# A fused vision tower on one core: weighted sums carried further, biased key pairs dealt, and a first group of two items

## What was changed

The order of the items is rewritten on all engines. Item 8 is scored ahead after item 7 and not after item 0, so that two items, 0 and 1, stand ahead of the spreading of the maxima. Its second scoring keeps place 4; its weighted sum, the first of a tile, moves from behind place 5 to behind place 7. The weighted sums of items 6 and 11 move into the next tile, where 7 and 12 already were; the latter move behind the second scoring of item 8. ScalarE takes the first stored exponential before it keeps item 2. A table PAIR_OF deals key pairs 0 to 3, where the bias can vary, to items 0, 2, 4 and 6. For a new image the values are turned in the order v2, v0, v1, v3, earlier than before.

```diff
-            AHEAD_ORDER = (0, 8, 1, 2, 9, 3, 10, 4, 5, 6, 7, 11, 12)
-            WEIGHTED_ORDER = (8, 0, 1, 2, 3, 9, 4, 5, 10, 6, 11, 7, 12)
-            SCORE_ORDER = (0, 8, 1, 2, -8, 9, 3, -9, 10, 4, -10, 5, 6, -11, 7, 11, -12, 12)
+            AHEAD_ORDER = (0, 1, 2, 9, 3, 10, 4, 5, 6, 7, 8, 11, 12)
+            WEIGHTED_ORDER = (8, 0, 1, 2, 3, 9, 4, 10, 5, 6, 11, 7, 12)
+            SCORE_ORDER = (0, 1, 2, 9, -8, 3, -9, 10, 4, -10, 5, 6, -11, 7, 8, 11, -12, 12)
+            PAIR_OF = (0, 4, 1, 5, 2, 6, 3, 7, 8, 9, 10, 11, 12)
...
                     for U in range(UNITS):
                         ahead(U + 1, 0, 0)
-                        ahead(U + 1, 8, 1)
-                        ahead(U + 1, 1, 2)
+                        ahead(U + 1, 1, 1)
                         spread_maxima(U)
+                        if U:
+                            weighted(U - 1, 6)
+                            weighted(U - 1, 11)
+                        if new_image(U):
+                            value_side(U // QT, 2, side(U, "v2"), X)
+                        ahead(U + 1, 2, 2)
+                        ahead(U + 1, 9, 3)
+                        again(U, 8, 4)
+                        if new_image(U):
+                            value_side(U // QT, 0, side(U, "v0"), X)
                         if U:
                             weighted(U - 1, 7)
                             weighted(U - 1, 12)
                         if new_image(U):
-                            value_side(U // QT, 2, side(U, "v2"), X)
-                        ahead(U + 1, 2, 3)
-                        again(U, 8, 4)
-                        ahead(U + 1, 9, 5)
-                        if new_image(U):
-                            value_side(U // QT, 0, side(U, "v0"), X)
-                        weighted(U, 8)
-                        ahead(U + 1, 3, 6)
-                        again(U, 9, 7)
-                        ahead(U + 1, 10, 8)
+                            value_side(U // QT, 1, side(U, "v1"), X)
+                        ahead(U + 1, 3, 5)
+                        again(U, 9, 6)
+                        ahead(U + 1, 10, 7)
                         if U + 2 < UNITS:
                             query_side(U + 2, side(U, "queries"), X)
+                        weighted(U, 8)
                         weighted(U, 0)
                         weighted(U, 1)
...
                         weighted(U, 9)
                         weighted(U, 4)
-                        weighted(U, 5)
+                        ahead(U + 1, 8, 14)
                         ahead(U + 1, 11, 15)
                         again(U, 12, 16)
                         ahead(U + 1, 12, 17)
                         weighted(U, 10)
-                        weighted(U, 6)
-                        weighted(U, 11)
+                        weighted(U, 5)
                         turn_maxima(U + 1)
+                    weighted(UNITS - 1, 6)
+                    weighted(UNITS - 1, 11)
...
                     for U in range(UNITS):
                         keep_scores(U + 1, 0, 0)
                         spread_out(U)
-                        keep_scores(U + 1, 1, 2)
-                        keep_scores(U + 1, 2, 3)
+                        keep_scores(U + 1, 1, 1)
+                        stored_exponentials(U, 0)
+                        keep_scores(U + 1, 2, 2)
                         exponentials(U, 8, 4)
-                        stored_exponentials(U, 0)
                         stored_exponentials(U, 1)
-                        keep_scores(U + 1, 3, 6)
-                        exponentials(U, 9, 7)
                         stored_exponentials(U, 2)
+                        keep_scores(U + 1, 3, 5)
+                        exponentials(U, 9, 6)
                         stored_exponentials(U, 3)
...
                     for U in range(UNITS):
                         widen_maxima(U)
                         maxima(U + 1, 0, 0)
-                        maxima(U + 1, 8, 1)
+                        maxima(U + 1, 1, 1)
                         lower_queries(U)
-                        maxima(U + 1, 1, 2)
...
+                        maxima(U + 1, 2, 2)
...
+                        maxima(U + 1, 9, 3)
                         if U:
                             evacuate(U - 1)
...
+                        maxima(U + 1, 8, 14)
                         maxima(U + 1, 11, 15)
                         maxima(U + 1, 12, 17)
                         join_maxima(U + 1)
```

More of the change, by code:

```diff
@@ L1106, in biased @@
                 b, q = divmod(U, QT)
-                return b * LATE + sum(late_keys(x) for x in range(q)) + min(2 * k, late_keys(q))
+                return b * LATE + sum(late_keys(x) for x in range(q)) + min(2 * PAIR_OF[k], late_keys(q))
             def scored_ahead(U, k):
@@ L1142, in sides @@
             def sides(U):
-                return (["spread"] + ["v2", "v0"] * new_image(U) + ["queries"] * (U + 2 < UNITS) + ["v1", "v3"] * new_image(U)
+                return (["spread"] + ["v2", "v0", "v1"] * new_image(U) + ["queries"] * (U + 2 < UNITS) + ["v3"] * new_image(U)
                         + ["turn"] * (U + 1 < UNITS))
@@ L1169, in scores @@
                             if k < 12:
-                                last = e.matmul(M[:, half, 0:HALF], keys(b)[at, 128 * (2 * k + half):128 * (2 * k + half + 1)],
+                                last = e.matmul(M[:, half, 0:HALF], keys(b)[at, 128 * (2 * PAIR_OF[k] + half):128 * (2 * PAIR_OF[k] + half + 1)],
                                                 qp[at, U % 3], start=True, stop=True)
@@ L1224, in weighted @@
                                 e.wait_ge(on["side_taken"].sem, on["side_taken"].at(6))
-                        if new_image(U) and k in (8, 0, 4, 12):
-                            e.wait_ge(on["side_taken"].sem, on["side_taken"].at(side(U, {8: "v2", 0: "v0", 4: "v1", 12: "v3"}[k]) + 1))
+                        if new_image(U) and k in (8, 0, 1, 12):
+                            e.wait_ge(on["side_taken"].sem, on["side_taken"].at(side(U, {8: "v2", 0: "v0", 1: "v1", 12: "v3"}[k]) + 1))
                         if k < STORED:
@@ L1234, in weighted @@
                             if k < 12:
-                                last = e.matmul(O[C * half:C * half + C, 0:HALF], vst[:, 2 * k + half], E[:, half],
+                                last = e.matmul(O[C * half:C * half + C, 0:HALF], vst[:, 2 * PAIR_OF[k] + half], E[:, half],
                                                 start=k == 8, stop=False)
@@ L1244, in _ @@
                     ahead(0, 0, 0)
-                    ahead(0, 8, 1)
-                    ahead(0, 1, 2)
-                    ahead(0, 2, 3)
+                    ahead(0, 1, 1)
+                    ahead(0, 2, 2)
+                    ahead(0, 9, 3)
                     for i in range(2):
                         value_side(0, i, i + 1, (X, O)[i])
[L1250 to L1253, removed]
+                    ahead(0, 3, 5)
+                    ahead(0, 10, 7)
+                    ahead(0, 4, 8)
+                    ahead(0, 5, 10)
                     for i in range(2, 4):
                         value_side(0, i, i + 1, (X, O)[i % 2])
-                    ahead(0, 5, 11)
-                    ahead(0, 6, 12)
-                    ahead(0, 7, 14)
+                    ahead(0, 6, 11)
+                    ahead(0, 7, 13)
+                    ahead(0, 8, 14)
                     ahead(0, 11, 15)
@@ L1285, in _ @@
                         if new_image(U):
[L1286 to L1289, removed]
+                            value_side(U // QT, 3, side(U, "v3"), X)
+                        ahead(U + 1, 4, 8)
+                        again(U, 10, 9)
+                        ahead(U + 1, 5, 10)
                         weighted(U, 2)
                         weighted(U, 3)
[L1292 to L1296, removed]
+                        ahead(U + 1, 6, 11)
+                        again(U, 11, 12)
+                        ahead(U + 1, 7, 13)
                         weighted(U, 9)
                         weighted(U, 4)
-                        weighted(U, 5)
+                        ahead(U + 1, 8, 14)
                         ahead(U + 1, 11, 15)
@@ L1326, in keep_scores @@
                             e.wait_ge(on["scored_ahead"].sem, on["scored_ahead"].at(scored_ahead(U, k)))
-                            if 2 * k + 1 < late_keys(U % QT):
+                            if 2 * PAIR_OF[k] + 1 < late_keys(U % QT):
                                 e.wait_ge(on["scores_biased"].sem, on["scores_biased"].at(biased(U, k) + 1))
@@ L1354, in spread_out @@
                         e.copy(spread[:], X[:, 0:HALF]).then_inc(on["maxima_spread"].sem, 1)
-                    for k, place in ((0, 0), (1, 2), (2, 3), (3, 6), (4, 9), (5, 11), (6, 12), (7, 14)):
+                    for k, place in ((0, 0), (1, 1), (2, 2), (3, 5), (4, 8), (5, 10), (6, 11), (7, 13)):
                         keep_scores(0, k, place)
@@ L1360, in _ @@
```

(61 more changed lines are left out.)

## The computation

```python
h = _layernorm(x, ln1_g, ln1_b)
q, k, v = jnp.split(h @ qkv_w + qkv_b, 3, axis=-1)
coords = jnp.arange(N)                              # N = 3136
rel_idx = coords[None, :] - coords[:, None] + (N - 1)
rel_bias = bias_table[rel_idx]                      # a table of 1023; out of range reads its last value
attn = jnp.einsum('bnc,bmc->bnm', q, k) + rel_bias
attn = jax.nn.softmax(attn, axis=-1) * scale
out = jnp.einsum('bnm,bmc->bnc', attn, v)
out = _layernorm(out @ proj_w + proj_b, ln2_g, ln2_b)
```

## Baseline

| what | value |
|---|---|
| median of 3 runs | 2407.26 us (2405.42 to 2408.92) |
| profiled execution: time / span | 2413.52 us / 2411.7 us |
| TensorE (PE) busy | 2020.0 us, 84% of the span |
| VectorE, ScalarE, GpSimd busy | 1703.2, 1399.3, 1312.6 us |
| mean granted clock of TensorE | 0.931 |
| GpSimd's subtraction of the spread maxima, L1319 | 224 of 2087 ns |
| exponential of a kept item on ScalarE, L1338 | 224 of 971 ns |
| exponential of an item scored again, L1346 | ends most of the weighted sums' waits |

### One profiled run, no edit

One profiled execution on the slowest core, in us unless ns is written; L12 is line 12 of the kernel. 1 busy time (PEld: TensorE's weight loads), 2 busy tenths in 40 slices (PEclk: granted clock), 3 DMA queues, 4 the chain that ended last, 5 costly groups with the idle time before them and its releaser, 6 DMA issues. The chain is left out here.

```text
span 2411.7 us, 43972 instructions
## 1 busy us (share of the span) xinstructions
PE 2020.0 (84%) x15732; PEld 971.5 (40%) x15732; DVE 1703.2 (71%) x3403; ACT 1399.3 (58%) x2323; POOL 1312.6 (54%) x678
## 2 busy tenths in 40 slices
PE   3249999987489996796699899989989997899997
PEld 0034555533345553343333343334334333444443
DVE  4568999965779997776656666666666664677874
ACT  1146676755456764466466566666666655565664
POOL 4746666623466665423455555555545655365655
PEclk9999999989589997897699899999999998899999
DMA  1000000000000000000200000000000000000000
GB/s 26 4 0 2 0 0 0 0 4 5 0 2 0 0 0 0 5 1 14 54 1 1 1 1 1 1 1 1 1 1 1 1 1 14 1 13 9 13 9 16
DMA packets 8629, 12.07 MB, mean 5 GB/s; under 512 B 4071, under 2 KB 6172, under 8 KB 8252
## 3 DMA queue, kind: packets, MB, share of 16 engines
q1 hardware_dynamic: 8508, 10.48, 1.7%
HBM read 4.05 MB, written 3.21 MB: 3 GB/s over the span
## 5 line engine op out<-in xcount | busy, mean ns | idle before, releaser
L1319 POOL TENSOR_TENSOR store<-store,spread 128x896 f32<-128x896 f32 x224 | 459.2, 2087 | 376.2 <-ACT spread L1354 363.4
L547 POOL TENSOR_TENSOR kbd<-ksb,heads 64x3136 f32<-64x3136 f32 x70 | 387.5, 5535 | 224.1 <-ACT ksb L634 224.1
L1416 DVE TENSOR_TENSOR running<-bank,running 128x448 f32<-128x448 f32 x392 | 235.5, 622 | 137.8 <-PE bank L1170 85.0
L246 POOL TENSOR_TENSOR stat<-stat,neghalf 112x8 f32<-112x8 f32 x98 | 164.3, 1676 | 251.3 <-DVE stat L227 247.2
L1332 ACT COPY store<-bank 128x448 f32<-128x448 f32 x224 | 121.3, 542 | 214.7 <-PE bank L1170 152.6
L584 PE MATMUL bank<-kbd,qwin 113*64 113x392 f32 x1072 | 227.5, 530 | 0.5
L1170 PE MATMUL bank<-qp,kno 64*128 64x448 f32 x896 | 209.6, 587 | 14.8 <-ACT store L1334 9.4
L1170 PE MATMUL bank<-qp,kno_late 64*128 64x448 f32 x896 | 204.8, 576 | 11.1 <-ACT store L1334 7.2
L693 DVE TENSOR_REDUCE mx<-bank 128x8 f32<-128x392 f32 x268 | 149.9, 559 | 85.0 <-PE bank L584 84.6
L1338 ACT ACTIVATE store<-store 128x896 f32<-128x896 f32 x224 | 206.8, 971 | 3.8 <-POOL store L1319 3.8
L1235 PE MATMUL bank<-store,vst 128*64 128x448 f32 x896 | 196.9, 549 | 1.0 <-ACT store L1338 0.8
(11 more groups left out here) (187 smaller groups left out, 3827.0 us busy)
## 6 DMA issues: line engine op xcount, KB each, us to landing
out<-xr SPq DMA_DIRECT2D x28, 112.0 KB
kno<-kno SPq DMA_DIRECT2D x2, 784.0 KB, 7.3
kno_late<-kno_late SPq DMA_DIRECT2D x2, 784.0 KB, 7.2
px<-in_x SPq DMA_DIRECT2D x4, 196.0 KB
ew<-in_ew SPq DMA_DIRECT2D x3, 256.0 KB, 3.7
biasT<-in_ext SPq DMA_DIRECT2D x1, 704.0 KB
qwin<-in_ident SPq DMA_DIRECT2D x32, 9.4 KB
w<-in_w SPq DMA_DIRECT2D x6, 64.0 KB, 2.2
```

The lines of the kernel that those rows point to most:

```text
L246: e.tensor_tensor(stat[:, 1, :], stat[:, 2, :], neghalf[:], ALU.pow).then_inc(on["rstd_ready"].sem, 1)
L547: e.tensor_tensor(kbd[0:C, k], ksb[:, :, 0:WN].unsqueeze(2).broadcast_to([C, NW, NH, WN]), heads[:].unsqueeze(1).unsqueeze(3).broadcast_to ...
L1319: e.tensor_tensor(kept(U, k), kept(U, k), spread[:].unsqueeze(1).broadcast_to([128, 2, HALF]), ALU.add).then_inc(on["stored_shifted"].sem, 1)
L1416: last = e.tensor_tensor(running[:, half], M[:, half, 0:HALF], running[:, half], ALU.max)
```

## A guess before measuring

TensorE was taken to bound the attention loop, busy 755.9 of 826.0 us. About 54 us of waits won, less 9 for the join, plus 9 from the clock, made 54 us: 2353 us, range 2330 to 2390.

## Timing with the edit

Faster: a run takes 1.8% less time than it did.

The kernel after takes 2366.03 us (median of 4 runs, 2360.11 to 2368.80), the kernel before 2408.09 us beside it (4 runs, 2405.42 to 2409.62). The ratio is 0.9823, with a 95% interval of 0.9800 to 0.9846: 42.1 us faster. The two profiled executions lie further apart than that, 2413.52 and 2360.11 us, since that of before is slower than all four of these runs and that of after is the fastest of its four; 4.4 us of their difference lie ahead of the attention, in code that did not change (the first query product starts at 1180.5 and at 1176.1 us).

A forecast was written before the change was run, and what follows sets the result against it.

The forecast's parts named there:

- The sums' wait for the exponential: Attention loop, item 8's weighted sum: TensorE's 40.6 us of waits for ScalarE's exponential, in 25 times, would all go.
- The wait for lowered queries: Behind the spreading of the maxima: 6 of 8.2 us of TensorE's waits would go, two older weighted sums standing there.
- The banks that ScalarE releases late: Biased pairs: dealing puts a plain pair between two biased ones on VectorE, taking 7 of 14.3 us of waits.
- The turning's wait for the join: Turning of the maxima: one weighted sum fewer ahead leaves a 0.3 us wait a tile, about 9 us in 28 tiles.
- The clock: TensorE in the attention loop: some 25 us lost to the lowered clock; fewer waits should return about 9 us.
- The slower side: ScalarE sits out GpSimd's subtraction every tile, releasing banks later: 67 us lost against 54 won, 2420 us; chance of slower 0.06.

## Review

### Why the prediction was right in its direction and range, and wrong in its parts

The kernel was forecast at 2353 us with a range of 2330 to 2390, and took 2366. The main cause was named rightly: weighted sums that stood too close behind what they or the next scores wait for. Moving the weighted sums of items 5, 6, 8 and 11, with every other part of the change left out, brings the kernel from 2411.1 to 2352.5 us; the rest of the change gives part of that back. The waits below are TensorE's in the attention loop, in the 27 tiles from the first turning of the maxima to the last. A plain tile is one without varying bias; a biased tile is one of the eight, two in each image, during which five or eight biased key tiles are scored.

**The sums' wait for the exponential: right.** It was put at 40.6 us, all of it to go. It was 39.5 us in the 27 tiles and is now 0 in the sums, with 1.3 us left in the scores. Moving item 8's sum alone, however, won only 29.8 us: the waits for PSUM banks that ScalarE had not yet copied rose from 14.3 to 34.2 us. The other moves were needed to keep the gain. Putting only the sums of items 6 and 11 back into their own tile cost 29.5 us.

**The wait for lowered queries: wrong.** Six of 8.2 us were to go because two older sums now stand behind the spreading of the maxima. But two stood there before as well, items 7 and 12; the change moved those behind the second scoring of item 8 and put 6 and 11 in their place. The scoring ahead of item 9 came in between too, but the queries are lowered later as well: in a biased tile the second scoring of item 8 starts 6.9 us after the turning of the maxima, where it was 6.6, and waits 0.71 us as before. VectorE now takes item 1's maxima ahead of the lowering, in two parts with a wait of 0.22 us for ScalarE's copy, where it took item 8's in one. The waits went from 9.4 to 11.3 us, with the turning of values included. In the kernel that moves only sums, with all four ahead of item 8's second scoring and the old order of the items, they were 1.0 us.

**The banks that ScalarE releases late: the term was too small and its reason wrong.** Dealing the biased pairs was to take 7 of 14.3 us. All 14.3 went, and not by dealing: without dealing they are gone too, and the kernel is 8.5 us faster, 2357.5 us. With only the sums moved 19.5 us of them remained, so what removed them lies in the rest of the change, most likely in the new orders of the items and of ScalarE; no run takes these apart. Dealing puts bias on items 4 and 6, late in the tile, where the scores that follow take over their banks three places on. There it makes the tile with eight of them 30.4 us instead of 29.1.

**The turning's wait for the join: right.** The wait for VectorE to join the two halves of the maxima was put at 9 us and grew by 10.5, from 1.9 to 12.4 us. Most of it comes from the sums that left the end of the tile: with only the sums moved it is 8.7 us, and with those of items 6 and 11 put back it is 2.0.

**Not seen: item 8's maxima at the end of a tile.** Item 8 is now scored ahead shortly before the single, item 12, which takes over its banks, so the single waits until VectorE has the maxima of item 8. About 8.1 us of this hide in the busy time of the single's scores (33.1 us, 25.0 before), and 4.4 us show as waits, which dealing makes: without it they are 0.2 us. With the sums moved and item 8 left at the head of the tile, the single's eight records take 0.92 us in a plain tile and not 1.29, and the tile takes 26.2 us, not 26.9.

**The clock: too small.** Nine of 25 us were to come back. The granted clock went from 0.96 to 1.00, and TensorE's busy time fell by 16.8 us although the single's scores count 8.1 us more, so by an estimate from these sums about 25 us came back. Before, the clock was below 1.00 only in the first tile (0.86) and in the eight biased tiles (0.90, one at 0.95); now it is 1.00 in all. Those eight gave 28.3 of the 50.1 us of the loop, 16.8 of it idle time and 11.5 busy time. One of them that had waited 2.6, 1.4 and 0.7 us at 0.91 runs at 1.00 when its longest wait is 0.71 us. The Trainium skill, page TensorE: Matmul & The Clock Gate, section "A second HAM failure mode: psum-queue depth-cycling", says of a bf16 kernel that frequent small idle times between groups of matmuls, caused by cycling through PSUM banks, make the clock go back and forth between its two levels and cost throughput. The trace agrees so far as the tiles at 0.86 to 0.95 are those in which TensorE was idle most, 3.3 to 4.7 us against 1.4 to 1.8 in the others. That shorter waits brought the clock back is argued and not shown, and idle time alone does not settle it: with item 8's sum alone moved, the second biased tile of each image is idle for 3.9 us and ran at 0.90 in two images and at 1.00 in the other two, and with the sums of items 6 and 11 put back the loop is idle for 56.9 us at 0.99. The first tile's 6.5 us may be chance: with a first group of three it runs at 0.84.

**The slower side** did not come. ScalarE did sit out GpSimd before stored exponentials, 44.6 us in 42 times, but in those 27 tiles TensorE waits for no bank that ScalarE has yet to copy. VectorE does wait longer for ScalarE's copies, 118.1 us where it was 48.0, mostly without harm: in a plain tile it still takes item 8's maxima about 0.1 us after their scores. In a biased tile with eight such keys, dealt, it waits 1.43 us for the copy of item 7 and comes to item 8's maxima 1.5 us after their scores. ScalarE's new order, which takes the stored exponential of item 6 ahead of that copy, has a part in this that no run measured.

Taken together, idle time fell by 33.3 us where 45 were forecast and busy time by 16.8 where 9 were; that the two misses nearly cancel, 50.1 us in the traced loop against 54, is luck. The medians show 42.1, less than the traced pair, because the traced execution of before lay 5 us above its median and that of after 6 us under.

How the change divides, in ratios to the kernel before: the moves of the sums of items 5, 6, 8 and 11 0.9753; item 8 at the end, the sums of 7 and 12 behind its second scoring, the group of two and the orders of ScalarE, of VectorE and of the values on top, 0.9789; dealing on top of that, 0.9823. The intervals of neighbouring steps touch or overlap, but the traced loops go the same way, 751.7, 753.8 and 760.4 us, or 721.7, 726.8 and 733.4 us without the first tile, whose clock differed. The middle step takes away the 19.5 us of waits for banks and brings waits for lowered queries (16.8 us, from 1.0), for the join (12.4, from 8.7) and inside the single's scores (7.3); which of its parts does which is not shown. In this order a group of two was worth 6.3 us over a group of three.

### What to carry to other kernels

When an engine that works in order waits for a result that it asked for itself a little earlier, put older work whose inputs are long ready between the asking and the use, and look at the next borrower of the same buffers too: moving one consumer removed its wait and, in a plain tile, turned about two fifths of it into a wait for a bank. Count what already stands in the gap before calling moved work an addition to it. Spreading the work of a helper evenly is no gain in itself: here, dealing the biased pairs saved 0.7 us at the head of a tile, cost more than that at its end, and made the kernel 8.5 us slower.

### What the runs showed of the hardware that was not expected

The mean granted clock of a whole execution does not rank the executions. Of the four runs of the kernel after, the two at 0.913 and 0.912 took 2360.1 and 2363.8 us, the two at 0.941 and 0.942 took 2368.8 and 2368.3 us. In the traced one, at 0.913, the clock is low in the first 200 us (0.63 and 0.56 in two stretches of 100 us, against 1.00 in the kernel before), where TensorE is busy less than half of the time (33.6 and 44.9 us), and the stages ahead of the attention end no later for it (1176.1 us, against 1180.5 before).

The stages ahead of the attention, the same in all kernels, ended between 1176.1 and 1181.1 us in seven traces: 5 us of spread, over a tenth of this change, and more than the step of 2 us between two of the loops above. Differences inside the loop were therefore read from the loop alone.
